# A transformer block in twelve slots a step: another order of PE's program, and one copy on GpSimd for ScalarE

## The chip, the core and the metric

The kernel runs on one core of a Trainium2 chip. The metric is the device time of one execution in microseconds (us), the median of several. PE is TensorE (PEld its weight loads), DVE VectorE, ACT ScalarE, POOL GpSimd, and SP the queue that issues nearly all DMAs.

## The reference

x has 32 batches of 256 rows of 128 numbers, fp32. Each batch goes through attention and a tree of soft decisions, both with a residual:

```python
x = x + layernorm(attention(layernorm(x)))    # 16 heads of 8, causal, softmax, then w_o
x = x + layernorm(tree(layernorm(x)))
# tree: gate = sigmoid((x @ Wq.T) @ routers.T), 255 gates in 8 levels;
# leaf_prob = product of gate or 1 - gate along each path, 256 leaves;
# (leaf_prob @ leaf_values) @ Wout_w.T + Wout_b
```

## The kernel before

A batch is one unit of pipelining. A step of the outer loop (39 of them, `steps()`) is cut into 12 slots, and each stage of a batch has a time T counted in slots: it stands in slot T % 12, and works on the batch that entered T // 12 steps ago. So one step holds pieces of seven or eight batches. All five engines run the same two loops, over steps and slots, each with its own list of stages; within a slot the order of an engine's instructions is the order of the `if b:` blocks in its program. Semaphores order the engines among themselves. On each engine a waiting instruction holds those written behind it.

The stages of one batch that matter here:

- LN1 and XT (slot 9): xn is transposed by PE, ScalarE copies it to xT. QK (slot 11): two fp32 matmuls of 256 columns give Q and K in a PSUM bank.
- Q and K are split in three bf16 parts. ScalarE copies the high part (`hi`, L515), VectorE subtracts it (`rest`, L702, slot 0), ScalarE copies rest to the middle part (`mid`, L520, slot 1), VectorE subtracts again (`low`, L708, slot 2). SP writes all parts to DRAM (spill, slot 4) and reads them back in twelve transfers as stacks qs and kd (slot 7, L360 and L363).
- V (slot 7): sixteen small matmul passes, 64 columns of the array each.
- Scores, twice. For the row maximum, PE computes ten units of scores in banks smax0 and smax1 in turn (L795, `mask_max` and `max_scores`), in slots 4, 5, 6, 7, 8, 10, 11, 0, 1, 2 of a step, and VectorE reduces each (L740, L745 with L748, L752). Unit n waits until the maximum of unit n - 2 is taken (L985). For the softmax, PE computes ten other units in sexp0 and sexp1 in the same slots for another batch, and ScalarE takes the exponential (L612). The matmuls of both kinds are interleaved, bf16, in tiles of 64 x 64 of the array. **U0 to U9** stands below for such a block of PE in one slot: U0 in slot 4, U1 in 5, U2 in 6, U3 in 7, U4 in 8, U5 in 10, U6 in 11, U7 in 0, U8 in 1, U9 in 2.
- After the maximum of U9 VectorE splits the maxima in three parts (split, L766 to L773, slot 2). M (slot 5) transposes them, ScalarE copies them to mrows, SP adds them to qs as rows.
- PV0 to PV3 (slots 2, 5, 8, 11): probabilities times V, fp32, 32 columns of the array each. ScalarE copies the sum to oraw; O (slot 4) transposes it; VectorE takes the reciprocal of the denominators (L718) and multiplies (`onorm`, L780, slot 4); OT (slot 6) transposes onorm; Y (slot 8) multiplies by w_o; then LN2 and the residual x1.
- X1T (slot 0), Z (slot 3), the tree on VectorE (slots 4 to 7, L676 to L688), LPT (slot 10), RET (slot 2), LN4, residual and store.

The jobs of PE other than scores and PV share three PSUM banks, `misc[slot % 3]`; a job waits until the one before it in its bank has been read (L884 to L892). In a slot PE's order is: the job of the slot, the unit of scores, the PV piece.

So one step on PE reads, with slots in brackets: [0] X1T U7 [1] U8 [2] RET U9 PV0 [3] Z [4] O U0 [5] M U1 PV1 [6] OT U2 [7] V U3 [8] Y U4 PV2 [9] XT [10] LPT U5 [11] QK U6 PV3.

Of the kernel before, what the change touches and what calls it, by code (L numbers as in the profile page):

```python
# [73 lines left out]
T_ORAW = 60  # L74
# [7 lines left out]
T_LN4_STATS, T_LN4_NORM, T_OUT, T_STORE = 86, 88, 88, 90  # L82

UNIT_SLOT = (0, 1, 2, 3, 4, 6, 7, 8, 9, 10)
MISC_JOBS = (J_XT, J_QK, J_V, J_M, J_O, J_OT, J_Y, J_X1T, J_Z, J_LPT, J_RET)
LAST = T_STORE // SLOTS
# [3 lines left out]
assert len({t % SLOTS for t in MISC_JOBS}) == len(MISC_JOBS)  # L90

# [69 lines left out]
def sandwich_kernel(nc, x, w_qkv, w_o, Wq, routers, leaf_keys, leaf_values, Wout_w, Wout_b, out):  # L161
# [3 lines left out]
    with ExitStack() as ctx:  # L165
# [207 lines left out]
        def _(pool):  # L373
# [38 lines left out]
            for st in steps():  # L412
                for slot in range(SLOTS):
# [32 lines left out]
        def _(act):  # L446
# [45 lines left out]
            for st in steps():  # L492
                for slot in range(SLOTS):
# [16 lines left out]
                    b = st.batch(slot, J_QK)  # L510
                    if b:
                        act.wait_ge(qk_ps, b.count(1, 1))
                        if b.has(2):
                            act.wait_ge(spilled[b.two], b.turns_of(2, 16, 2))
                        copy(parts[b.two][:, 0::3, :], misc[slot % MISC_BANKS][:, :].rearrange("p (a n) -> p a n", a=2)  # L515
                             ).then_inc(hi_ready, 1)
# [8 lines left out]
                    b = st.batch(slot, J_V)  # L525
                    if b:
                        act.wait_ge(v_ps, b.count(1, 1))
                        if b.has(4):
                            act.wait_ge(pv_ps, b.count(4, -12))
                        else:  # L530
                            act.wait_ge(buffers_set, 1)
                        for ab in range(2):
                            rows = slice(64 - 64 * ab, 128 - 64 * ab)
                            last = copy(vaug[b.four][rows, :, :, 16 * ab:16 * ab + DK],
                                        misc[slot % MISC_BANKS][rows, 0:256].rearrange("p (s h d) -> p s h d", s=STRIPS, d=DK))
                        last.then_inc(v_ready, 1)
                    b = st.batch(slot, J_M)
                    if b:
                        act.wait_ge(m_ps, b.count(1, 1))
                        if b.has(2):  # L540
                            act.wait_ge(mrows_in[b.two], b.turns_of(2, 32, 2))
                        copy(mrows[b.two][:, :], m_view(slot)).then_inc(mrows_ready, 1)
                    b = st.batch(slot, T_ORAW)
                    if b:
                        act.wait_ge(pv_ps, b.count(4, 4))
                        if b.has(2):
                            act.wait_ge(o_ps, b.count(1, -1))
                        copy(oraw[b.two][:, :], pvps[:, :]).then_inc(oraw_ready, 1)
# [44 lines left out]
                    b = st.batch(slot, J_RET)  # L593
                    if b:
                        act.wait_ge(ret_ps, b.count(1, 1))
# [20 lines left out]
        def _(dve):  # L616
# [73 lines left out]
            for st in steps():  # L690
                for slot in range(SLOTS):
# [5 lines left out]
                    if b:  # L697

                        dve.wait_ge(hi_ready, b.count(1, 1))
                        if b.has(2):  # L700
                            dve.wait_ge(lo_ready, b.count(1, -1))
# [91 lines left out]
        def _(pe):  # L793
# [83 lines left out]
            for st in steps():  # L877
                for slot in range(SLOTS):
# [61 lines left out]
                    if b:  # L940
                        pe.wait_ge(oT_ready, b.count(1, 1))
                        if not b.has(1):
                            pe.wait_ge(w_ready, 2)
# [105 lines left out]
```

## Time and profile before

| | |
|---|---|
| median of 3 runs | 517.07 us (516.78 to 519.6) |
| profiled execution | 515.97 us, span 514.2 us |
| PE busy | 466.1 us, 91% |
| ACT busy | 428.3 us, 83% |
| DVE busy | 417.5 us, 81% |
| POOL busy | 182.7 us, 36% |
| maxima on DVE, L740, L745, L748, L752 | 687, 553, 283, 684 ns each |
| exponentials on ACT, L612 | 320 of 597 ns |
| mean granted clock of PE | 0.96 of full |

The span is the time from the first to the last instruction; the rest of the execution's time lies around it. A matmul is recorded once for each pass, and an fp32 one has two records. In the timeline, neighbouring instructions of one form are merged in a row with their count; a row shows the start in us, the time taken, the engine, the line and the tiles, and in brackets the idle time before it with what ended it. PE's instructions overlap, so that the time from one start to the next says what a piece costs, not the time taken.

### The profile page before, as it was taken

The page shows a single profiled execution, that of the slowest core. Times are in us where ns is not written, and L with a number is a line of the kernel's source. Part 1 is how long each engine was busy: PE and PEld are TensorE (multiplying, and loading weights), DVE is VectorE, ACT ScalarE, POOL GpSimd, SP SyncE. Part 2 cuts the span into 40 slices and gives each one's busy share as a digit, 9 for nine tenths or more (in the row PEclk, how much of TensorE's full clock was granted, in tenths as well). Part 3 has the DMA queues.
Part 4 walks back from the last instruction along what each step waited for, and adds up shares of the span by engine and source line. Part 5 has one row for each costly group of instructions (what it writes and reads, how often), then busy time and mean ns, then how long its engine had stood idle before and what let it go on. Part 6 is the DMA issues. An engine that isn't in the chain of part 4 may idle for free.

```text
span 514.2 us, 23649 instructions
## 1 busy us (share of the span) xinstructions
PE 466.1 (91%) x9075; PEld 326.2 (63%) x9075; DVE 417.5 (81%) x1468; ACT 428.3 (83%) x1226; POOL 182.7 (36%) x402
## 2 busy tenths in 40 slices
PE   3468889999999999999999999999999999989952
PEld 2345556767676677767667776766677676666641
DVE  2576778899999998898888999999899999876432
ACT  2324788999999999999999999999999999978852
POOL 7100022443344433434434433444334343223341
PEclk9976899999999999999999999999999999999976
DMA  2243333333433333333333343334443343310000
GB/s 82 88 118 105 98 103 103 99 107 100 113 107 113 116 116 99 100 116 109 108 112 114 108 109 105 111 108 116 118 113 92 105 104 106 96 44 15 12 11 20
DMA packets 59586, 49.11 MB, mean 96 GB/s; under 512 B 11090, under 2 KB 53330, under 8 KB 59474
## 3 DMA queue, kind: packets, MB, share of 16 engines
q1 hardware_dynamic: 58480, 47.14, 31.6%
q8 instruction: 72, 1.18, 1.0%
q10 hardware_dynamic: 994, 0.46, 0.3%
q14 instruction: 40, 0.33, 0.2%
HBM read 30.02 MB, written 16.78 MB: 91 GB/s over the span
## 4 chain that ended last, share of the span: by engine, by line
PE 57%; SPq 14%; DVE 7%; issue 7%; ACT 6%; DMA 5%; POOL 3%; ACTq 1%; POOLq 0%; DVEq 0%
PE misc L795 20%; PE smax L795 14%; PE pvps L795 10%; SPq L360 6%; SPq L363 6%; DMA qs<-spill 5%; PE sexp L795 4%; PE misc L936 2%; PE misc L898 2%; SPq L347 1%; PE misc L952 1%; POOL rstd L402 1%; PE misc L928 1%; PE misc L965 1%; ACT probs L612 1%
## 5 line engine op out<-in xcount | busy, mean ns | idle before, releaser
L612 ACT ACTIVATE probs<-sexp 128x512 f32<-128x512 f32 x320 | 189.6, 597 | 5.4 <-PE sexp L795 4.7
L795 PE MATMUL smax<-kd,qs 48*64 48x256 bf16 (+3 forms) x2048 | 126.3, 234 | 0.0
L795 PE MATMUL sexp<-qs,kd 51*64 51x256 bf16 (+3 forms) x2048 | 124.3, 231 | 0.0
L795 PE MATMUL smax<-mask,identb 64*64 64x256 bf16 (+1 forms) x640 | 88.9, 275 | 12.7 <-DMA qs<-spill 8.8
L740 DVE TENSOR_REDUCE mx<-smax 128x2 f32<-128x512 f32 x128 | 87.6, 687 | 15.7 <-PE smax L795 14.4
L795 PE MATMUL pvps<-probs,vaug 128*32 128x256 f32 (+3 forms) x2048 | 96.7, 307 | 0.0
L402 POOL TENSOR_TENSOR rstd<-vare,neghalf 128x2 f32<-128x2 f32 x128 | 89.1, 696 | 10.0
L795 PE MATMUL sexp<-identb,mask 64*64 64x256 bf16 (+1 forms) x640 | 87.9, 271 | 0.0
L795 PEld LDWEIGHTS smax<-kd,qs 48*64 48x64 bf16 x2048 | 87.6, 109 | 0.4
L795 PEld LDWEIGHTS sexp<-qs,kd 51*64 51x64 bf16 x2048 | 86.5, 108 | 0.0
L745 DVE TENSOR_REDUCE mx<-smax 128x2 f32<-128x384 f32 x128 | 70.8, 553 | 8.0 <-PE smax L795 8.0
L795 PEld LDWEIGHTS smax<-mask,identb 64*64 64x64 bf16 x640 | 34.6, 105 | 60.1 <-DVE mx L740 14.8
L399 POOL TENSOR_TENSOR vare<-msq,eps 128x2 f32<-128x2 f32 x64 | 13.6, 212 | 152.5 <-ACT square L483 152.5
L795 PEld LDWEIGHTS pvps<-probs,vaug 128*32 128x32 f32 x2048 | 51.1, 109 | 23.1 <-issue 10.5
L399 POOL TENSOR_TENSOR vare<-mv,eps 128x2 f32<-128x2 f32 x64 | 12.6, 198 | 124.5 <-DVE mv L666 124.5
L682 DVE SCALAR_TENSOR_TENSOR tree<-u,tree 128x4 f32<-128x4 f32 (+2 forms) x192 | 42.9, 223 | 3.6
L752 DVE TENSOR_REDUCE mx<-smax 128x4 f32<-128x512 f32 x64 | 43.8, 684 | 1.9 <-PE smax L795 1.9
L583 ACT ACTIVATE u<-misc,rstd 128x256 f32<-128x256 f32 x64 | 26.9, 471 | 19.2 <-PE misc L795 19.2
L686 DVE SCALAR_TENSOR_TENSOR tree<-u,tree 128x4 f32<-128x4 f32 (+2 forms) x192 | 40.4, 211 | 0.0
L795 PE MATMUL misc<-xT,wqk 128*128 128x256 f32 x128 | 38.4, 426 | 2.0 <-ACT xT L448 2.0
L483 ACT ACTIVATE square<-misc 128x128 f32<-128x128 f32 x128 | 33.9, 275 | 5.9 <-PE misc L795 5.8
L500 ACT ACTIVATE xn<-xin,nmr,rstd 128x128 f32<-128x128 f32 x64 | 28.1, 494 | 12.3 <-POOL nmr L409 12.3
(110 smaller groups left out, 989.2 us busy)
## 6 DMA issues: line engine op xcount, KB each, us to landing
spill<-parts SPq DMA_DIRECT2D x32, 384.0 KB, 2.9
kd<-spill SPq DMA_DIRECT2D x64, 96.0 KB
qs<-spill SPq DMA_DIRECT2D x64, 96.0 KB
xin<-in_L_attn_x_dram SPq DMA_DIRECT2D x32, 128.0 KB, 2.6
kd<-spill SPq DMA_DIRECT2D x64, 64.0 KB
qs<-spill SPq DMA_DIRECT2D x64, 64.0 KB
out_dram<-outb SPq DMA_DIRECT2D x32, 128.0 KB, 2.0
kd<-spill SPq DMA_DIRECT2D x64, 32.0 KB
```

Of the source, the lines that this page charges most:

```text
L360: sp.dma_start(kd[b.four][rows, :, :].rearrange("p h t -> p (h t)"), rows_of[ab, :, 3 + part:4 + part, :].broadcast_to([DK, n, PAIRS * 256 ...
L363: sp.dma_start(qs[b.four][rows, :, :].rearrange("p h t -> p (h t)"), rows_of[ab, :, 0:n, :]).then_inc(stacked[b.four], 16)
L402: nc.gpsimd.tensor_tensor(rstd[k][two][:, :], vare[k][two][:, :], neghalf[:, :], ALU.pow).then_inc(step, 1)
L483: nc.scalar.activation(square[:, k // 2, b.two, t, :], src[:, 128 * t:128 * t + 128], ACT.Square, scale=float(D) ** -0.5, accum_out=msq[k] ...
L500: nc.scalar.activation(xn[b.two][:, t, :], xin[b.eight][:, t, :], ACT.Identity, bias=nmr[b.two][:, t:t + 1], scale=rstd[0][b.two][:, t:t + ...
L612: nc.scalar.activation(probs[b.two][:, n, :], sexp[n % 2][:, :], ACT.Exp, scale=float(DK) ** -0.5).then_inc(exp_done, 1)
L682: nc.vector.scalar_tensor_tensor(out=L[:, :, 2 * n:4 * n:2], in0=U[:, :, n - 1:2 * n - 1], scalar=1.0, in1=L[:, :, n:2 * n], op0=ALU.subtr ...
L686: nc.vector.scalar_tensor_tensor(out=dst, in0=U[:, :, n - 1:2 * n - 1], scalar=1.0, in1=L[:, :, n:2 * n], op0=ALU.add, op1=ALU.mult).then_ ...
L740: nc.vector.tensor_reduce(mx[b.two][:, first:first + 2, 3], S.rearrange("p (h t) -> p h t", h=2), AX_X, ALU.max).then_inc(max_done, 1)
L745: nc.vector.tensor_reduce(mx[b.two][:, first:first + 2, 2], S.rearrange("p (h t) -> p h t", h=2)[:, :, 0:192], AX_X, ALU.max)
L752: nc.vector.tensor_reduce(mx[b.two][:, first:first + 4, 1], S.rearrange("p (h t) -> p h t", h=4), AX_X, ALU.max).then_inc(max_done, 1)
L795: return nc.tensor.matmul(dst, lhsT, rhs, start=start, stop=stop, skip_group_check=True)
```

## The change

Four jobs leave the head of their slot on PE: M goes to the slot before, ahead of its unit (AHEAD); V behind the unit of its slot (MIDDLE); RET and QK to the end of their slot, behind unit and PV piece (END). PE's step then reads: [0] X1T U7 [1] U8 [2] U9 PV0 RET [3] Z [4] O M U0 [5] U1 PV1 [6] OT U2 [7] U3 V [8] Y U4 PV2 [9] XT [10] LPT U5 [11] U6 PV3 QK.

The other engines follow: on ScalarE the copies of V, oraw, hi and RET stand behind the exponential of their slot (in this order), and the copy of mrows ahead of that of slot 4; on VectorE rest stands behind the maximum of U7 in slot 0; the copy of mid is an instruction of GpSimd in slot 1. oraw is copied at the end of slot 11 (T_ORAW 59 for 60), and the end of a batch (LN4 norm, residual, store) comes one slot later, by which the store follows the stacking transfers in SP's slot 7.

```diff
-T_ORAW = 60
+T_ORAW = 59
...
-T_LN4_STATS, T_LN4_NORM, T_OUT, T_STORE = 86, 88, 88, 90
+T_LN4_STATS, T_LN4_NORM, T_OUT, T_STORE = 86, 89, 89, 91
...
+AHEAD, FRONT, MIDDLE, END = range(4)
+PLACE = {J_M: AHEAD, J_V: MIDDLE, J_RET: END, J_QK: END}
...
+def placed(st, slot, job, place):
+
+    return st.batch(slot, job) if PLACE.get(job, FRONT) == place else None
...
+                    b = st.batch(slot, T_QK_MID)
+                    if b:
+                        pool.wait_ge(rest_ready, b.count(1, 1))
+                        nc.gpsimd.tensor_copy(parts[b.two][:, 1::3, :], rest[b.two][:, :, :]).then_inc(mid_ready, 1)
...
-                    b = st.batch(slot, T_QK_MID)
-                    if b:
-                        act.wait_ge(rest_ready, b.count(1, 1))
-                        copy(parts[b.two][:, 1::3, :], rest[b.two][:, :, :]).then_inc(mid_ready, 1)
...
+                    b = st.batch(slot + 1, J_M) if slot + 1 < SLOTS else None
+                    if b:
+                        act.wait_ge(m_ps, b.count(1, 1))
...
+                        copy(mrows[b.two][:, :], m_view(slot + 1)).then_inc(mrows_ready, 1)
                     for n in range(UNITS):
                         b = st.batch(slot, T_EXP + UNIT_SLOT[n])
...
@@ def _(dve):
-                    b = st.batch(slot, T_QK_REST)
-                    if b:
-
-                        dve.wait_ge(hi_ready, b.count(1, 1))
...
+                    b = st.batch(slot, T_QK_REST)
+                    if b:
+
+                        dve.wait_ge(hi_ready, b.count(1, 1))
...
@@ def _(pe):
+            def misc_jobs(st, slot, place):
+
+                bank = misc[slot % MISC_BANKS]
+                if any(placed(st, slot, t, place) for t in MISC_JOBS):
...
+                b = placed(st, slot, J_XT, place)
...
             for st in steps():
                 for slot in range(SLOTS):
...
+                    misc_jobs(st, slot, FRONT)
+                    if slot + 1 < SLOTS:
+                        misc_jobs(st, slot + 1, AHEAD)
                     for n in range(UNITS):
...
+                    misc_jobs(st, slot, MIDDLE)
                     for j in range(4):
                         b = st.batch(slot, T_PV[j])
...
+                    misc_jobs(st, slot, END)
```

`misc_jobs` holds the same wait for the bank and the same blocks for the eleven jobs as L884 to L974.

## Rows read from the trace of the kernel before

**Rows 1.** Timeline, PE: transposes of xn, first and last of 27 steps.

```profile
71.61 0.44 PE L898 MATMUL misc<-ident,xn 128*128 128x128 f32 x2
...
432.62 0.44 PE L898 MATMUL misc<-ident,xn 128*128 128x128 f32 x2
```

**Rows 2.** Waits: waiter, releaser, us in total, times, longest.

```profile
PEld smax L795 <- DMA qs<-spill: 13.3, 19, 3.7
```

**Rows 3.** Timeline, PE, from OT through U7 to the next OT.

```profile
262.20 0.41 PE L936 MATMUL misc<-ident,onorm 128*128 128x128 f32 x2
...
263.01 0.69 PE L795 MATMUL misc<-wT,xT 128*64 128x64 f32 x16
263.62 0.30 PE L795 MATMUL smax<-mask,identb 64*64 64x256 bf16 x2
...
264.09 0.71 PE L795 MATMUL misc<-woc,oT 128*128 128x128 f32 x4
...
266.56 0.24 PE L795 MATMUL smax<-mask,identb 64*64 64x128 bf16 x2
...
267.02 1.10 PE L795 MATMUL misc<-xT,wqk 128*128 128x256 f32 x4
268.05 0.24 PE L795 MATMUL smax<-mask,identb 64*64 64x128 bf16 x2
...
268.45 0.86 PE L795 MATMUL pvps<-probs,vaug 128*32 128x192 f32 x24
269.25 0.44 PE L952 MATMUL misc<-ident,x 128*128 128x128 f32 x2
269.62 0.30 PE L795 MATMUL smax<-mask,identb 64*64 64x256 bf16 x2
...
269.98 0.28 PE L795 MATMUL smax<-mask,identb 64*64 64x256 bf16 x2
...
270.97 0.39 PE L795 MATMUL misc<-lva,lpT 128*128 128x128 f32 x2
271.19 0.39 PE L795 MATMUL misc<-lvb,lpT 128*128 128x128 f32 x2
271.51 0.30 PE L795 MATMUL smax<-mask,identb 64*64 64x256 bf16 x2
...
272.54 1.13 PE L795 MATMUL misc<-wg,x1T 128*128 128x256 f32 x4
273.50 0.60 PE L928 MATMUL misc<-ident,oraw 128*128 128x128 f32 x4
...
275.90 0.44 PE L936 MATMUL misc<-ident,onorm 128*128 128x128 f32 x2
```

**Rows 4.** Timeline, DVE: rest, maxima of U7 and U8, low, onorm, maximum of U1.

```profile
269.63 0.66 DVE L702 TENSOR_TENSOR rest<-misc,parts 128x512 f32<-128x512 f32 x1
270.26 0.56 DVE L745 TENSOR_REDUCE mx<-smax 128x2 f32<-128x384 f32 x1
...
270.93 0.55 DVE L745 TENSOR_REDUCE mx<-smax 128x2 f32<-128x384 f32 x1
...
271.59 0.68 DVE L708 TENSOR_TENSOR parts<-rest,parts 128x512 bf16<-128x512 f32 x1
...
275.32 0.42 DVE L780 TENSOR_TENSOR onorm<-misc,rden 128x256 f32<-128x256 f32 x1
...
276.08 0.69 DVE L740 TENSOR_REDUCE mx<-smax 128x2 f32<-128x512 f32 x1
```

**Rows 5.** POOL: two rows of the timeline, then two groups by line.

```profile
269.79 0.20 POOL L399 TENSOR_TENSOR vare<-mv,eps 128x2 f32<-128x2 f32 x1 [1.34 <-DVE mv L666]
270.07 0.70 POOL L402 TENSOR_TENSOR rstd<-vare,neghalf 128x2 f32<-128x2 f32 x1
...
L428 POOL TENSOR_TENSOR x<-xin,yn 128x256 f32<-128x256 f32 x32 | 23.3, 728 | 25.7 <-ACT yn L489 25.7
...
L419 POOL MEMSET kd<- 128x2048 bf16 x3 | 5.3, 1806 | 0.0
```

More of the change, by code:

```diff
@@ L524, in _ @@
                         copy_fused()
[L525 to L548, printed above, removed]
                     b = st.batch(slot, J_OT)
@@ L877, in _ @@
             for st in steps():
                 for slot in range(SLOTS):
-                    bank = misc[slot % MISC_BANKS]
                     if st.number == 1 and slot == 0:
@@ L883, in _ @@
                         fuse_weights()
-                    if any(st.batch(slot, t) for t in MISC_JOBS):
-                        for before in range(slot - MISC_BANKS, slot - SLOTS - 1, -MISC_BANKS):
-                            t = next((t for t in MISC_JOBS if (t - before) % SLOTS == 0), None)
-                            b = t and st.batch(before, t)
-                            if b:
-                                read, per, plus = misc_read[t]
-                                pe.wait_ge(read, b.count(per, plus))
-                                break
@@ L894, in _ @@
-                    b = st.batch(slot, J_XT)
-                    if b:
-                        pe.wait_ge(xn_ready, b.count(2, 2))
-                        for t in range(2):
-                            last = nc.tensor.transpose(bank[:, 128 * t:128 * t + 128], xn[b.two][:, t, :], ident[:, :])
-                        last.then_inc(xT_ps, 1)
-                    b = st.batch(slot, J_QK)
-                    if b:
-                        if not b.has(1):
-                            pe.wait_ge(wqkv_copied, 3)
-                        pe.wait_ge(xT_ready, b.count(1, 1))
-                        for j in range(2):
-                            last = mm(bank[:, 256 * j:256 * j + 256], wqk[:, j, :], xT[b.two][:, :], True, True)
-                        last.then_inc(qk_ps, 1)
@@ L932, in _ @@
-                    b = st.batch(slot, J_OT)
-                    if b:
-                        pe.wait_ge(onorm_ready, b.count(1, 1))
-                        for t in range(2):
-                            last = nc.tensor.transpose(bank[:, 128 * t:128 * t + 128],
-                                                       onorm[b.two][:, t, :, :].rearrange("p h d -> p (h d)"), ident[:, :])
-                        last.then_inc(oT_ps, 1)
-                    b = st.batch(slot, J_Y)
[L940 to L943, printed above, removed]
-                        for t in range(2):
-                            last = mm(bank[:, 128 * t:128 * t + 128], oT[b.two][:, 128 * t:128 * t + 128],
-                                      woc[:, :], True, True)
-                        last.then_inc(y_ps, 1)
@@ L961, in _ @@
-                    b = st.batch(slot, J_LPT)
-                    if b:
-                        pe.wait_ge(tree_step, b.count(TREE, TREE))
-                        for t in range(2):
-                            nc.tensor.transpose(bank[:, 256 * t:256 * t + 128], tree[b.two][:, t, HALF:2 * HALF], ident[:, :])
-                            last = nc.tensor.transpose(bank[:, 256 * t + 128:256 * t + 256], right[b.two][:, t, :], ident[:, :])
-                        last.then_inc(lpT_ps, 1)
-                    b = st.batch(slot, J_RET)
```

184 lines of the change are left out of this document (124 added, 60 removed).

## The prediction

> **What bounds the kernel now.** First I read the two first views of the page: PE 91% busy, ACT 83%, DVE 81%, and from the fourth slice to the thirty-sixth nothing changes. So one steady step repeats, and a number per step times the number of steps is the gain. Two transposes of xn 26 steps apart start at 71.61 and 432.62 us [rows 1]: 361.0 / 26 = 13.88 us a step. Next, the waits: PE's are small, and the one on the stacking DMA is 13.3 us in all, in 19 places [rows 2]. A busy PE alone does not say that PE decides, so I followed one step in the timelines, by what must precede what. In [rows 3] and [rows 4], with U7 for unit 7 and so on (U7 in slot 0 of a step, U9 in slot 2, U0 in slot 4):
> U7 starts on PE at 269.62; VectorE's maximum of it starts at 270.26, 0.64 later. From there VectorE works without a gap through the maxima of U7 and U8, the low part, the maximum of U9, the split, statistics, the reciprocal, the maximum of U0, to onorm at 275.32 (5.06 us), and the transpose of onorm (OT) starts on PE at 275.90 (0.58). From OT to the next U7 PE has its own program: 262.20 to 269.62, 7.42 us. The loop is 0.64 + 5.06 + 0.58 + 7.42 = 13.70 us, and it is closed. That is the floor; the 0.18 up to the mean of 13.88, 4.7 us over 26 steps, fits in those 13.3 us. The reader is to see that between U7 and OT VectorE decides and PE has slack, and from OT to U7 PE decides and VectorE has slack. A saving counts only on its own side of the loop.
>
> **What the new order of PE brings.** A change of the kind of matmul has a price: the last two pairs of RET's passes start 0.22 apart (270.97, 271.19) and the unit behind them 0.32 later (271.51), where U7 and U8, of one kind, follow each other with nothing between [rows 3]. So 0.10 us for a change out, about as much for one in.
> OT to U7, the side where PE counts, by groups of [rows 3]. Before: OT to V 0.81, V to U3 0.61, U3 to Y 0.47, Y to U5 2.47, which stays; U5 to QK 0.46, QK to U6 1.03, U6 and PV3 to X1T 1.20, X1T to U7 0.37. Sum 7.42. After: OT, then U2 and U3 back to back (0.36 for the first, as U7 to U8), so OT to V is 0.34 + 0.36 + 0.47 = 1.17 (the 0.34 is 0.81 less the 0.47 of a unit). V to Y stays 0.61, since V fills 64 columns of the array and Y all 128. That is 1.78 for 1.89 up to Y: 0.11 saved; if V and Y count as one kind, 0.21. In the other group, U5 to U6 without QK between is 0.31 (estimate: 0.40, such a unit up to PV3 (268.05 to 268.45), less one change), U6 with PV3 1.20, QK 0.96 (as Z between PV0 and O, 272.54 to 273.50), X1T 0.31 without its change in: 2.78 for 3.06, 0.28 saved. Together 0.39 to 0.41; I take 0.41.
> RET beside PV0 and Z saves three changes, some 0.30, and M beside O at most 0.2. Both lie between U7 and OT, where PE waits for VectorE anyway: nothing. Were VectorE out of the way they would count in full (second rival).
> The Trainium skill, TensorEngine Tiling (Array Packing), Key Properties, says that changing the tiling mode drains the TensorE. By that rule, and not by data type, V to Y (both fp32) keeps its change, and the saving is the lower of my two; the sum by the other reading would be 0.10 us a step less. The trace has fp32 neighbours that differ in tiling, but the rows quoted do not settle it.
>
> **What the new order of VectorE costs.** QK now follows PV3, so its result is there only just before X1T, and rest moves behind the maximum of U7. Today rest starts at 269.63 and ends where the maximum's data arrive: it fills a gap and costs nothing [rows 4]. Behind the maximum it stands in the gapless stretch: 270.26 - 269.63 = 0.63 us added. The cover is gone and nothing new lies in the gap.
> Then low waits for mid, which GpSimd makes from rest. Counted from the start of rest: low would be due after rest and the maximum of U8, 0.63 + 0.66 (270.93 to 271.59) = 1.29. Mid is there after rest's 0.66, a hand-over, its duration d, and another hand-over. A hand-over is 0.08 (269.79 + 0.20 to 270.07 on GpSimd [rows 5]). So low waits s = 0.82 + d - 1.29 = d - 0.47. No GpSimd copy is in the trace. From below: a memset of 2048 bf16 takes 1.81 us, a quarter is 0.45, so s = 0. From above: the addition of 256 elements takes 0.73 and a pair-sized one about 0.20; twice the 0.53 plus 0.20 is 1.26, so s = 0.79 [rows 5]. I take 0.73: that addition reads two inputs, 512 elements a partition as the copy does; s = 0.26. Queued behind low on VectorE are the maximum of U9 and the split, for which M waits on PE, and behind M all of U0.
> For the same price the skill (GPSIMD Engine Reference, Performance versus the Vector engine) measures 769 ns for 512 elements of a tight one-input loop. By that s would be 0.30, a microsecond over the run; no run here shows it.
> ScalarE loses a copy of 0.63 us a step. It has no place in the loop, so nothing is gained; it only pays for hi being later there. In GpSimd's order only the rstd of slot 2 is queued behind mid, and its squares come later now, with RET.
>
> **A new wait.** U2 and U3 now touch. U3 needs the bank of U1, so the maximum of U1 done. That one starts at 276.08 [rows 4], 0.18 after OT, takes 0.69, and a hand-over from VectorE to PE is 0.16 (onorm's end 275.32 + 0.42 to 275.90): OT + 1.03. Without V between, U3 could start at OT + 0.34 + 0.36 = OT + 0.70. PE stalls 0.33; I take 0.30, and 0.15 to 0.35 as its bounds. U9 too stands before the end of the maximum of U7, some 0.75 us, but on VectorE's side of the loop: nothing. In the queue of U9 also PV0, RET, Z and O are held, and all are still done before M.
>
> **The DMAs.** On SP the store of the output now comes behind the twelve stacking transfers instead of before them, so they are issued earlier by its place; the spill ahead of them follows low, 0.63 + 0.26 us later, but SP stood waiting for mrows behind it until now. With a longer step the stack has more time until U0. The excess of 0.18 over the floor may go. Bounds: 0 (stays) to -0.18; I take it as gone.
>
> **Sum.** 13.70 + 0.63 + 0.26 + 0.30 - 0.41 = 14.48 us a step, against a mean of 13.88: +0.60. Over the 26 steps between the two rows +15.6 us; of the five filling steps before, three have the full VectorE stretch, at half the price, +1; the draining steps have no QK, so 0. Together +17 us. The profiled execution had 514.2 us of span and 1.8 around it, 515.97 us, so 533 us. The median of the runs is 1.1 us above the profiled one: 534 us.
>
> **Rivals.**
> 1. The copy on GpSimd is at the dear end (1.26 us). For: two-input rows run at 2 ns an element. Against: it reads one input. s = 0.79: 15.01 a step, +1.13, 31 us with the filling steps: 548 us.
> 2. The other side: PE's program decides, as a floor. It needs rest not to lengthen VectorE's stretch, that is the maximum of U7 no longer waiting for PE at 0.64 and GpSimd hidden. Then the loop is 13.70 - 0.41 = 13.29, with the excess gone 0.59 less than now, 15 us: 502 us; if half of rest is hidden, 510. For: PE is the busiest engine, and 0.7 us or more of changes goes. Against: 270.26 is just 0.64 behind U7, so the maximum cannot be earlier. It decides once rest, s and the stall add to less than 0.41 + 0.18.
> 3. No difference: mid is hidden (s = 0), the stall before U3 is small and both savings are at their best: 13.70 + 0.63 + 0.10 - 0.51 = 13.92, the mean of now; 516 to 520 us.
> 4. The change does not do what it says: putting equal kinds together saves nothing on PE (each change is made up elsewhere). For: how two such units close up is shown only by one pair. 13.70 + 0.63 + 0.26 + 0.30 = 14.89, +1.01: 545 us.
>
> **Chances.** Forecast (loop by VectorE's longer stretch, 522 to 542) 0.60; rival 1 0.13; rival 4 0.07; rival 3 0.09; rival 2 0.11. About 0.5% is what a measurement of this kernel can tell from no change. Slower 0.60 + 0.13 + 0.07 less 0.01, which goes to no difference (a forecast that ends at its low end): 0.79; same 0.10; faster 0.11. The range of 8 in 10 takes in most of rivals 4 and 1 above and part of rival 3 below: 518 to 547. The likeliest case alone: 522 to 542.
>
> **What would show it.** Steps of 14.3 to 14.7 us between transposes of xn. On VectorE rest right behind the maximum of U7, with a gap before that maximum where rest stood, and a gap of about 0.26 before low, ended by GpSimd. A wait of PE before M or U0 of 0.5 us or more, and one of about 0.3 before the mask of U3, both ended by VectorE. QK to X1T near 0.96 and U5 to U6 near 0.31. Fewer waits on qs<-spill. Wrong it is if the maximum of U7 starts less than 0.6 us behind U7 on PE, if PE does not wait for VectorE around M, or if a step is under 13.9 us.

## The result, and the profile after

| | before | after |
|---|---|---|
| median | 517.85 us (516.78 to 519.6, 4 runs) | 528.66 us (526.98 to 529.5, 4 runs) |
| ratio | | 1.0211, 95% interval 1.0167 to 1.0255 |
| profiled execution | 515.97 us, span 514.2 | 529.25 us, span 527.5 |

The changed kernel is slower by 2.1%, some 11 us. The prediction was 534 us, 518 to 547. The page after, busy time and share of the span by engine:

```profile
PE 454.7 (86%) x9075; PEld 333.6 (63%) x9075; DVE 416.3 (79%) x1468; ACT 418.0 (79%) x1194; POOL 203.1 (39%) x434
```

PE has 11.4 us less work than the 466.1 before and the execution is 13.3 us longer: busy time left the busiest engine and did not shorten anything.

The length of a step: the transposes of xn in PE's timeline, the same two of 27 as in [rows 1].

```profile
74.09 0.44 PE L901 MATMUL misc<-ident,xn 128*128 128x128 f32 x2
...
445.31 0.44 PE L901 MATMUL misc<-ident,xn 128*128 128x128 f32 x2
```

371.22 / 26 = 14.28 us a step, where it was 13.88: +10.2 us of the 13.3. Of the rest +2.5 come in the first steps (74.09 against 71.61) and 0.6 behind the last. Most steps take 14.20 to 14.26 us.

PE's timeline through one step, from U7 to the next, which answers to [rows 3]:

```profile
263.86 0.30 PE L802 MATMUL smax<-mask,identb 64*64 64x256 bf16 x2
...
265.31 0.30 PE L802 MATMUL smax<-mask,identb 64*64 64x256 bf16 x2 [0.57 <-DVE mx L746]
...
268.24 0.60 PE L931 MATMUL misc<-ident,oraw 128*128 128x128 f32 x4
268.89 0.23 PE L923 MATMUL misc<-identb,mparts 128*96 128x128 bf16 x1
269.05 0.24 PE L802 MATMUL smax<-mask,identb 64*64 64x128 bf16 x2
...
270.82 0.41 PE L939 MATMUL misc<-ident,onorm 128*128 128x128 f32 x2 [0.23 <-DVE onorm L787]
271.16 0.30 PE L802 MATMUL smax<-mask,identb 64*64 64x256 bf16 x2
...
271.76 0.30 PE L802 MATMUL smax<-mask,identb 64*64 64x256 bf16 x2
...
272.22 0.69 PE L802 MATMUL misc<-wT,xT 128*64 128x64 f32 x16
272.84 0.71 PE L802 MATMUL misc<-woc,oT 128*128 128x128 f32 x4
...
275.31 0.24 PE L802 MATMUL smax<-mask,identb 64*64 64x128 bf16 x2
...
275.62 0.22 PE L802 MATMUL smax<-mask,identb 64*64 64x128 bf16 x2
...
276.79 1.13 PE L802 MATMUL misc<-xT,wqk 128*128 128x256 f32 x4
277.75 0.38 PE L955 MATMUL misc<-ident,x 128*128 128x128 f32 x2
278.06 0.30 PE L802 MATMUL smax<-mask,identb 64*64 64x256 bf16 x2
```

VectorE's in the same step, which answers to [rows 4] (L760 is rest, L706 low, L780 the end of the split, L787 onorm), and two rows of GpSimd's:

```profile
264.50 0.56 DVE L743 TENSOR_REDUCE mx<-smax 128x2 f32<-128x384 f32 x1 [0.31 <-PE smax L802]
...
265.17 0.68 DVE L760 TENSOR_TENSOR rest<-misc,parts 128x512 f32<-128x512 f32 x1
265.77 0.55 DVE L743 TENSOR_REDUCE mx<-smax 128x2 f32<-128x384 f32 x1
266.23 0.28 DVE L746 TENSOR_REDUCE mx<-smax 128x2 f32<-128x128 f32 x1
266.56 0.69 DVE L706 TENSOR_TENSOR parts<-rest,parts 128x512 bf16<-128x512 f32 x1
...
268.55 0.19 DVE L780 TENSOR_TENSOR mparts<-mrest,mparts 128x32 bf16<-128x32 f32 x1
...
269.66 0.69 DVE L738 TENSOR_REDUCE mx<-smax 128x2 f32<-128x512 f32 x1
270.26 0.41 DVE L787 TENSOR_TENSOR onorm<-misc,rden 128x256 f32<-128x256 f32 x1
...
271.03 0.68 DVE L738 TENSOR_REDUCE mx<-smax 128x2 f32<-128x512 f32 x1
```

```profile
265.92 0.61 POOL L430 CAST parts<-rest 128x512 bf16<-128x512 f32 x1 [0.67 <-DVE rest L760]
...
271.05 0.72 POOL L453 TENSOR_TENSOR outb<-x,retn 128x256 f32<-128x256 f32 x1
```

The loop as the prediction drew it, read again: U7 263.86 to its maximum 264.50, 0.64; to onorm 270.26, 5.76; to OT 270.82, 0.56; to the next U7 278.06, 7.24. Sum 14.20. Before it was 0.64 + 5.06 + 0.58 + 7.42 = 13.70. So 0.70 came in on VectorE's side and only 0.18 went on PE's. Rest stands right behind the maximum of U7, and in front of that maximum VectorE is now idle for 0.31 us, where rest used to fill the time ("[0.31 <-PE smax L802]").

The waits (waiter, releaser, us in total, times, longest), first one of the changed kernel, then the same one of the kernel before, where L748 is what is L746 now:

```profile
PEld smax L802 <- DVE mx L746: 22.6, 32, 0.7
```

```profile
PEld smax L795 <- DVE mx L748: 7.1, 25, 0.9
```

The wait on the stacking DMA [rows 2] has shrunk from 13.3 us in 19 places to one of 2.7. The wait for these maxima has grown from 7.1 us to 22.6: in each step U9, back to back with U8, now waits for the maximum of U7 ("[0.57 <-DVE mx L746]" at 265.31). It starts 1.09 us behind U8 (264.22), where U8 starts 0.36 behind U7, so 0.73 us of PE's time are new here.

### The profile page after: what moved, and what is told of

The parts are those of the page before. It is cut to its first block, busy times and chain, and to the rows that moved or that the text cites. A ratio compares the mean times of both kernels' runs of the same rounds, so it can differ in the third digit from the quotient of the medians.

```text
span 527.5 us, 23649 instructions
## 1 busy us (share of the span) xinstructions
PE 454.7 (86%) x9075; PEld 333.6 (63%) x9075; DVE 416.3 (79%) x1468; ACT 418.0 (79%) x1194; POOL 203.1 (39%) x434
## 4 chain that ended last, share of the span: by engine, by line
PE 48%; DVE 30%; issue 10%; POOL 6%; ACT 5%; ACTq 1%; DVEq 0%; POOLq 0%
PE misc L802 17%; PE smax L802 13%; PE pvps L802 8%; DVE mx L738 7%; DVE mx L750 4%; POOL parts L430 4%; DVE rest L760 3%; PE sexp L802 3%; PE misc L901 2%; DVE onorm L787 2%; DVE mx L746 2%; DVE tree L693 2%; DVE stats L667 1%; DVE mv L673 1%; PE misc L955 1%
## 5 line engine op out<-in xcount | busy, mean ns | idle before, releaser
L588 ACT ACTIVATE probs<-sexp 128x512 f32<-128x512 f32 x320 | 180.9, 601 | 12.8 <-PE sexp L802 8.4
L802 PE MATMUL smax<-kd,qs 48*64 48x256 bf16 (+3 forms) x2048 | 120.9, 235 | 0.0
L802 PE MATMUL sexp<-qs,kd 51*64 51x256 bf16 (+3 forms) x2048 | 117.7, 231 | 0.0
L802 PE MATMUL smax<-mask,identb 64*64 64x256 bf16 (+1 forms) x640 | 88.1, 272 | 25.0 <-DVE mx L746 17.3
L802 PE MATMUL pvps<-probs,vaug 128*32 128x256 f32 (+3 forms) x2048 | 97.4, 308 | 0.0
L409 POOL TENSOR_TENSOR rstd<-vare,neghalf 128x2 f32<-128x2 f32 x128 | 90.6, 708 | 10.0
L802 PEld LDWEIGHTS smax<-kd,qs 48*64 48x64 bf16 x2048 | 88.1, 110 | 0.6
L802 PE MATMUL sexp<-identb,mask 64*64 64x256 bf16 (+1 forms) x640 | 86.6, 267 | 0.6 <-ACT probs L588 0.6
L802 PEld LDWEIGHTS sexp<-qs,kd 51*64 51x64 bf16 x2048 | 86.7, 108 | 0.0
L802 PEld LDWEIGHTS smax<-mask,identb 64*64 64x64 bf16 x640 | 35.0, 106 | 60.0 <-DVE mx L746 22.6
L802 PEld LDWEIGHTS pvps<-probs,vaug 128*32 128x32 f32 x2048 | 51.5, 110 | 23.1 <-issue 12.5
L689 DVE SCALAR_TENSOR_TENSOR tree<-u,tree 128x4 f32<-128x4 f32 (+2 forms) x192 | 41.6, 217 | 3.6
L802 PE MATMUL misc<-xT,wqk 128*128 128x256 f32 x128 | 39.0, 430 | 1.1 <-ACT xT L459 1.1
L430 POOL CAST parts<-rest 128x512 bf16<-128x512 f32 x32 | 19.6, 611 | 51.0 <-DVE rest L760 51.0
L693 DVE SCALAR_TENSOR_TENSOR tree<-u,tree 128x4 f32<-128x4 f32 (+2 forms) x192 | 38.3, 200 | 0.0
```

Of the source, the lines that this page charges most:

```text
L409: nc.gpsimd.tensor_tensor(rstd[k][two][:, :], vare[k][two][:, :], neghalf[:, :], ALU.pow).then_inc(step, 1)
L430: nc.gpsimd.tensor_copy(parts[b.two][:, 1::3, :], rest[b.two][:, :, :]).then_inc(mid_ready, 1)
L588: nc.scalar.activation(probs[b.two][:, n, :], sexp[n % 2][:, :], ACT.Exp, scale=float(DK) ** -0.5).then_inc(exp_done, 1)
L689: nc.vector.scalar_tensor_tensor(out=L[:, :, 2 * n:4 * n:2], in0=U[:, :, n - 1:2 * n - 1], scalar=1.0, in1=L[:, :, n:2 * n], op0=ALU.subtr ...
L693: nc.vector.scalar_tensor_tensor(out=dst, in0=U[:, :, n - 1:2 * n - 1], scalar=1.0, in1=L[:, :, n:2 * n], op0=ALU.add, op1=ALU.mult).then_ ...
L802: return nc.tensor.matmul(dst, lhsT, rhs, start=start, stop=stop, skip_group_check=True)
```

## The experiments

Ratios are to the kernel before on the same chip in the same hour, each with its 95% interval. "Step" is the length of most steps between transposes of xn; the mean is over the same 26.

| run | step, us | mean step | median, us | ratio |
|---|---|---|---|---|
| before | 13.65 to 13.85 | 13.885 | 517.85 | 1 |
| after | 14.23 | 14.278 | 528.66 | 1.0211 (1.0167 to 1.0255) |
| e1_mid_gpsimd | 13.98 | 14.079 | 517.13 | 0.9997 (0.9955 to 1.004) |
| e2_mid_scalar | 14.22 | 14.295 | 529.45 | 1.0244 (1.0177 to 1.0311) |
| e3_qk_front | 14.77 | 14.748 | 541.38 | 1.0477 (1.0407 to 1.0546) |
| e4_low_gpsimd | 13.96 and 14.58 | 14.214 | 529.18 | 1.0244 (1.0166 to 1.0321) |
| e5_rest_behind | 15.20 | 15.176 | 556.09 | 1.069 (1.0632 to 1.0747) |
| e6_qk_front_out8 | 14.23 | 14.233 | 526.29 | 1.0121 (1.0063 to 1.0179) |
| e8_ln1_out8 | 13.67 | 13.666 | 508.43 | 0.9783 (0.9708 to 0.9859) |
| e9_best | 13.66 | 13.625 | 507.42 | 0.9748 (0.9692 to 0.9804) |
| e10_v_front | 14.08 | 14.152 | 524.92 | 1.0093 (1.0062 to 1.0124) |
| e11_after_ln1_out8 | 14.20 | 14.192 | 527.35 | 1.0112 (1.0065 to 1.0158) |
| e12_m_front | 14.08 | 14.040 | 521.22 | 1.0022 (0.9987 to 1.0057) |
| e13_m_onorm | 13.73 | 13.700 | 510.4 | 0.9789 (0.9742 to 0.9837) |

Theory at the start: the loss is VectorE's longer stretch (rest, and low waiting for the middle copy) and the stall of U3. Rivals: GpSimd's copy is the loss; or the new order of PE is.

### One part alone: the copy on GpSimd, in the kernel before

```diff
 @block.scalar
-                    b = st.batch(slot, T_QK_MID)
-                    if b:
-                        act.wait_ge(rest_ready, b.count(1, 1))
-                        copy(parts[b.two][:, 1::3, :], rest[b.two][:, :, :]).then_inc(mid_ready, 1)
 @block.gpsimd
+                    b = st.batch(slot, T_QK_MID)
+                    if b:
+                        pool.wait_ge(rest_ready, b.count(1, 1))
+                        nc.gpsimd.tensor_copy(parts[b.two][:, 1::3, :], rest[b.two][:, :, :]).then_inc(mid_ready, 1)
```

> The kernel before with one part of the change alone: mid is copied by GpSimd in slot 1, PE's order and all else as before. My theory (the step is a loop of VectorE from U7 to OT and PE from OT to U7, and mid enters it only if low waits for it): rest ends 0.66 after its start, GpSimd is busy with rstd until about 1.15 us after U7, so mid is there at about 1.9 us after U7, and low is due at 1.97. Low waits 0 to 0.05 us: 13.70 to 13.75 us a step at the floor, time 514 to 519 us, the same as before. Rival A (the slowdown is GpSimd's copy, which is slower to hand over than ScalarE's): low waits 0.13 us or more here too, and the time is 3 us or more above before. Rival B (ScalarE's load matters): 2 us or more below before.

Ratio 0.9997: no difference. U7 to OT takes 6.27 us (272.54 to 278.81), as before, so low does not wait for the copy. But in the profiled execution (521.05 us, the longest of its ten) most steps take 13.98, where before they vary from 13.65 to 14.58, and this was not expected. GpSimd's and VectorE's rows in one timeline, right behind onorm:

```profile
264.58 0.73 POOL L446 TENSOR_TENSOR outb<-x,retn 128x256 f32<-128x256 f32 x1
264.72 0.61 DVE L682 SCALAR_TENSOR_TENSOR tree<-u,tree 128x4 f32<-128x4 f32 x1
```

A step of the tree that takes 0.16 us elsewhere takes 0.61 and ends with GpSimd's residual addition of the output (outb, L446), 265.33 against 265.31. With the copy in GpSimd's program this happens in 29 places. In the kernel before it happens in 16, 7.3 us more in all, at 109.78 us for one; 11 of them, 5.4 us, lie in the 26 steps. So the 0.18 us by which the old mean stands over its floor is not only the stacking DMA, to which the prediction gave all of it.

### The other part alone: the new order with the copy on ScalarE

```diff
 @block.gpsimd
-                        nc.gpsimd.tensor_copy(parts[b.two][:, 1::3, :], rest[b.two][:, :, :]).then_inc(mid_ready, 1)
 @block.scalar
+                        copy(parts[b.two][:, 1::3, :], rest[b.two][:, :, :]).then_inc(mid_ready, 1)
```

> The changed kernel with its other part alone: the copy of mid goes back to ScalarE (slot 1, ahead of the exponential), the new order of PE stays. My theory: low waits for a copy of 0.63 us as it did for one of 0.61, so 0.13 us again; but ScalarE now stands in slot 1 until rest is done, 2 us after U7, with the exponentials, the squares of RET and the copy that M's bank waits for behind it. Step 14.25 to 14.50 us at the floor (14.23 in the changed kernel), time 0 to 7 us above the changed kernel, 528 to 536. Rival (GpSimd's copy is the cost of the change): the step falls to 13.9 or less and the time to 520 or less.

14.22 us a step, ratio 1.0244, and its interval overlaps that of the full change: no difference can be told. VectorE's timeline, rest and low:

```profile
264.82 0.68 DVE L760 TENSOR_TENSOR rest<-misc,parts 128x512 f32<-128x512 f32 x1
...
266.19 0.69 DVE L706 TENSOR_TENSOR parts<-rest,parts 128x512 bf16<-128x512 f32 x1
```

From rest to low 1.37 us, in the changed kernel 265.17 to 266.56, 1.39. ScalarE's copy takes 0.63 us and GpSimd's 0.61. The order of PE and of rest is the whole loss; the engine of the copy is indifferent, and low waits the 0.1 us for ScalarE as well.

### QK back to the front of its slot

```diff
-PLACE = {J_M: AHEAD, J_V: MIDDLE, J_RET: END, J_QK: END}
+PLACE = {J_M: AHEAD, J_V: MIDDLE, J_RET: END}
```

with the high copy ahead of the exponentials and rest ahead of the maxima again.

> The changed kernel with QK back at the head of slot 11, its copy ahead of the exponential and rest ahead of the maximum of U7 as before. M, V and RET stay at their new places, mid on GpSimd. My theory: rest is in the gap before the maximum again, so VectorE's side of the loop is 6.28 us as before. But two units that touch wait for a maximum: U9 starts 1.45 us after U7 whatever VectorE does later, and with RET, Z, O and M behind it PE itself needs 6.4 to 6.5 us from U7 to OT; OT to U7 is 7.42 - 0.11 + 0.24 = 7.55. Floor 13.9 to 14.05, time 519 to 525. Rival (only rest's place counts, PE has slack from U7 to OT as in the prediction): 13.83, 516 to 519. Second rival (the cost is GpSimd or something else): stays at 14.2, 527 or more.

541.38 us, far from what was expected. Rest fills its gap again, but in each step the same meeting as above comes at a worse place. GpSimd, VectorE and PE in one timeline:

```profile
264.26 0.73 POOL L453 TENSOR_TENSOR outb<-x,retn 128x256 f32<-128x256 f32 x1
264.31 0.70 DVE L693 SCALAR_TENSOR_TENSOR tree<-u,tree 128x8 f32<-128x8 f32 x1
...
265.66 0.30 PE L802 MATMUL smax<-mask,identb 64*64 64x256 bf16 x2 [0.59 <-DVE mx L747]
```

The tree step is held 0.54 us, the maximum of U1 stands behind it, and U3 waits 0.59 us for that maximum. OT to U7 becomes 8.05 us, and U7 to OT, with U9 and RET as in the changed kernel, 6.72. The run says nothing on QK before the meeting is gone.

```diff
-T_LN4_STATS, T_LN4_NORM, T_OUT, T_STORE = 86, 89, 89, 91
+T_LN4_STATS, T_LN4_NORM, T_OUT, T_STORE = 86, 89, 92, 93
```

> The kernel of e3_qk_front (changed kernel, QK and rest back ahead) with the addition for the output (outb, GpSimd) moved behind the rstd of slot 8, and the store behind it. In e3_qk_front a tree step of VectorE that starts 0.05 us after outb takes 0.70 instead of 0.16 us in every step. Theory (VectorE's operations on two SBUF operands are held while GpSimd's long addition runs): with outb where VectorE has only maxima, that tree step takes 0.16, U3 starts 0.54 earlier, and the step falls from 14.77 to 14.2 to 14.3 us, time 526 to 531. What is left over the 13.70 are the stalls of units that touch. Rival (the tree step waits for something else, such as its own operand): 14.7 or more, 539 to 543.

With the addition three slots later one tree step is held in the whole run, and the step falls from 14.77 to 14.23: the meeting was the cause. That is the step of the changed kernel, though rest is off VectorE's stretch. In PE's timeline U7 to OT takes 6.72 us (264.47 to 271.19) instead of 6.96, with O to M at 0.44, and OT to U7 takes 7.51 instead of 7.24, since QK's changes of kind are back. So taking the 0.60 of rest away gives 0.24 and no more; something else than VectorE's queue then holds U7 to OT. The last experiments go after that.

### Low on GpSimd

VectorE's block of low is taken out, and GpSimd computes it right behind mid:

```diff
 @block.gpsimd
+                        pool.wait_ge(mid_ready, b.count(1, 1))
+                        nc.gpsimd.tensor_tensor(parts[b.two][:, 2::3, :], rest[b.two][:, :, :],
+                                                parts[b.two][:, 1::3, :], ALU.subtract).then_inc(lo_ready, 1)
```

> The changed kernel with low computed by GpSimd right behind mid, not by VectorE in slot 2. My theory: VectorE's stretch from the maximum of U7 to onorm loses 0.60 for low and its wait of 0.13, so 5.03 us for 5.76. Then PE decides from U7 to OT too, with U9 at 1.45 us after U7 and about 5.0 us from there to OT: 6.4 to 6.5 for 6.97. With 7.24 from OT to U7 the floor is 13.65 to 13.85, time 514 to 520: the whole loss of the change is gone with one VectorE instruction. Rival A (PE has slack there): 13.50, 511 or less. Rival B (VectorE's stretch does not set the step): stays within 2 us of the changed kernel. A subtraction of two 512-element operands on GpSimd should take 1.1 to 1.3 us, an estimate from its 0.73 for 256 elements.

Steps of 13.96 and 14.58 alternate, ratio 1.0244. GpSimd and VectorE in one timeline:

```profile
265.93 1.15 POOL L434 TENSOR_TENSOR parts<-rest,parts 128x512 bf16<-128x512 f32 x1
...
266.47 0.65 DVE L773 CAST mparts<-mx 128x32 bf16<-128x32 f32 x1
```

The subtraction of 512 elements takes 1.15 us on GpSimd, and the first operation of the split, 0.18 us as a rule, takes 0.65 and ends with it. What low leaves on VectorE, 0.60 us, is mostly paid back there. In the shorter steps U7 to OT takes 6.72 us (277.76 to 284.48) instead of 6.96, the same as in the run before this one: again the relief of VectorE gives 0.24 and no more. The longer steps are those in which outb holds a tree step (at 270.09, 0.71 us for 0.16): U3 then follows U2 after 1.14 us, not 0.60. Of the wait of low alone the run says little.

### Rest behind the maximum, in the kernel before

The block of `rest` moves behind the maxima, as in the change; all else is as before.

> The kernel before with one edit: rest stands behind the maximum of U7 in VectorE's slot 0, not ahead of it. PE's order, the engines of all copies and every time stay. My theory (VectorE's stretch from the maximum of U7 to OT is gapless, rest lay in the gap ahead of it): the stretch grows by rest's 0.60 and by a wait of low of about 0.13, and neither saving nor stall of PE's new order is there: 13.70 + 0.73 = 14.4 us a step, 0.5 us over the mean of before, time 528 to 533. Rival A (PE's own order made the change slow, rest's place is of no account): 13.9 or less, time within 3 us of before. Rival B (half and half): 521 to 526.

556.09 us, 15.20 a step: 1.5 us over the floor of before, and 0.73 was expected. PE's row of the first pass of RET:

```profile
264.13 0.49 PE L795 MATMUL misc<-lva,lpT 128*128 128x128 f32 x2 [1.17 <-DVE rest L753]
```

RET uses the PSUM bank of QK again and at the head of slot 2 waits 1.17 us until rest (263.39, 0.68 us) has read it; U9 and all behind it wait too (VectorE idles 0.39 us for U9). ScalarE stands 0.82 us before the copy of mid until rest is done. U7 to OT takes 7.51 us (262.08 to 269.59) where it took 6.28, so this side has +1.23. The other 0.27 are not the wait of RET: they lie from OT to U7 (7.69 for 7.42), where outb now holds a tree step in nearly every step (30 places, at 269.71 0.70 us for 0.16), as in the run with QK in front. I had priced rest by its own duration and left out who waits for its bank. Rest behind the maximum is bearable only with RET at the end of its slot, so these two edits of the change belong together.

### V back to the front of its slot

```diff
-PLACE = {J_M: AHEAD, J_V: MIDDLE, J_RET: END, J_QK: END}
+PLACE = {J_M: AHEAD, J_RET: END, J_QK: END}
```

> The changed kernel with V put back to the head of its slot (ahead of U3), and its copy on ScalarE back to its old place; all else as changed. Theory (the stall before U3 is a term of 0.24 us a step and the change of kind saved by V a term of 0.11): U2 to U3 comes out without a wait, OT to U7 is 7.24 - 0.24 + 0.11 = 7.11 us and the step 14.10 us, 3.4 us less over 26 steps: 525 us. Rival (the stall only stands in for work that comes anyway, another wait takes its place): the step stays at 14.23 us, 529 us. Third case (GpSimd's residual addition, or the tree, falls together with another VectorE operation in the moved pattern): over 14.3 us.

PE's timeline, OT and the next U7:

```profile
284.88 0.41 PE L939 MATMUL misc<-ident,onorm 128*128 128x128 f32 x2 [0.23 <-DVE onorm L787]
...
292.00 0.30 PE L802 MATMUL smax<-mask,identb 64*64 64x256 bf16 x2
```

OT to U7 takes 7.12 us, 7.11 expected, and the step 14.08: ratio 1.0093. V behind its unit saves a change of kind, 0.11 us, and costs the stall, 0.24. Of the four moves this one loses on its own side.

### What holds U7 to OT

In the kernel before, first, statistics and residual are moved:

```diff
-T_LN1_STATS, T_LN1_NORM = 3, 6
+T_LN1_STATS, T_LN1_NORM = -2, 6
-T_LN4_STATS, T_LN4_NORM, T_OUT, T_STORE = 86, 88, 88, 90
+T_LN4_STATS, T_LN4_NORM, T_OUT, T_STORE = 86, 88, 92, 93
```

(slot 10 instead of 3 for the first norm's statistics, with batch 0 done ahead of the loops).

> The kernel before with two moves that leave PE's order alone: the statistics of the first layer norm (0.39 + 0.29 us of VectorE in slot 3, inside its gapless stretch) go to slot 10 of the step before, where VectorE waits for PE and for x1; and the addition for the output goes behind the rstd of slot 8, away from the tree steps. Theory: VectorE's side of the loop falls from 6.28 by up to 0.68, and PE's own 6.20 from U7 to OT takes over: 13.54 to 13.65 us a step, with the 16 held tree steps of before gone; mean 13.6 for 13.88, time 507 to 511. Rival (PE alone sets the step already, VectorE's load is of no account): the floor stays at 13.68, time 514 or more.

508.43 us, one tree step held, so the excess over the floor is gone. But the floor itself only falls from 13.70 to 13.67, though VectorE's stretch has 0.68 us less work. PE's timeline, U7, O, U0, OT:

```profile
266.31 0.30 PE L800 MATMUL smax<-mask,identb 64*64 64x256 bf16 x2
...
270.20 0.60 PE L933 MATMUL misc<-ident,oraw 128*128 128x128 f32 x4
270.73 0.24 PE L800 MATMUL smax<-mask,identb 64*64 64x128 bf16 x2
...
272.57 0.41 PE L941 MATMUL misc<-ident,onorm 128*128 128x128 f32 x2
```

U7 to OT takes 6.26 us, where it took 6.28 before [rows 3]: O to U0 0.53 instead of 0.62, U0 to OT 1.84 instead of 1.78, since OT waits for onorm behind the maximum of U0. One step later in the kernel before (U7 at 283.31, OT at 289.58) these pieces are 0.53 and 1.85 already, and the side 6.27. So PE was full there too, but for some 0.1 us, and the slack that the prediction gave it does not exist. The same edit on the changed kernel:

> The changed kernel with the statistics of the first norm moved from slot 3 to slot 10 and the residual addition to slot 8, as in the run that did this to the kernel before. It takes 0.68 us out of VectorE's stretch between the maximum of U7 and onorm. Theory (VectorE alone sets U7 to OT; PE has slack there): the step falls by 0.68 to 13.55 us, 511 us. Rival (RET at the end of slot 2 makes PE the bound there as soon as VectorE is shorter: U7 to O takes 4.38 us since U9 waits for the maximum of U7 first and RET comes behind it, O to M 0.44 without a wait, M to U0 0.16, U0 to OT 1.78, 6.76 in all; with 7.24 from OT to U7 14.00 us): the step falls by 0.23 only, 523 us. In either case U5 to U6 may take up to 0.25 us more, because the statistics stand ahead of a maximum there (13.80 or 14.25 us then, 517 or 530 us).

14.20 us a step: next to nothing, ratio 1.0112. Neither the theory (13.55) nor the rival (14.00) gave this. PE's timeline (U7, O, M, OT), then VectorE's row that ends the split:

```profile
261.44 0.30 PE L807 MATMUL smax<-mask,identb 64*64 64x256 bf16 x2
...
265.86 0.60 PE L936 MATMUL misc<-ident,oraw 128*128 128x128 f32 x4
266.50 0.23 PE L928 MATMUL misc<-identb,mparts 128*96 128x128 bf16 x1
...
268.40 0.41 PE L944 MATMUL misc<-ident,onorm 128*128 128x128 f32 x2 [0.20 <-DVE onorm L792]
```

```profile
266.16 0.19 DVE L785 TENSOR_TENSOR mparts<-mrest,mparts 128x32 bf16<-128x32 f32 x1
```

The split ends at 266.35 (266.16 + 0.19), M starts at 266.50, U0 0.16 behind it, then the maximum of U0, onorm, OT: U7 to OT is 6.96 us as in the changed kernel (263.86 to 270.82), with 0.68 us less of work. O to M is 0.64 us, and 0.43 where M does not wait (in the last run below): M waits for the split. The statistics stand behind the split, so they are not in this chain. By moving M ahead of U0 the change made a second path, split to M to U0 to onorm, that is as long as VectorE's own queue (268.74, the end of the split, to 268.89, the start of M, in the changed kernel). To test it, M goes back behind U0:

```diff
-PLACE = {J_M: AHEAD, J_V: MIDDLE, J_RET: END, J_QK: END}
+PLACE = {J_V: MIDDLE, J_RET: END, J_QK: END}
```

> The run with the first norm's statistics out of slot 3 and the residual addition in slot 8 on the changed kernel (14.20 us a step), with M put back to the head of slot 5, behind U0. Theory (M ahead of U0 ties U0 to VectorE: split, M, U0, maximum of U0, onorm, OT is a chain of its own, and it kept that run at 14.20): U0 no longer waits for the split, U0 starts 0.60 us behind O instead of 0.80, and the step is about 14.02 us, 523 us, where PE's own program with U9 held by the maximum of U7 (U7 to O 4.38, O to U0 0.60, U0 to OT 1.78, OT to U7 7.24: 14.00) is the floor. Rival (something else holds the step, not M): 14.20 us, 527 us.

PE's timeline, O, U0, OT and U7:

```profile
265.25 0.60 PE L936 MATMUL misc<-ident,oraw 128*128 128x128 f32 x4
265.78 0.24 PE L807 MATMUL smax<-mask,identb 64*64 64x128 bf16 x2
...
267.63 0.41 PE L944 MATMUL misc<-ident,onorm 128*128 128x128 f32 x2
...
274.86 0.30 PE L807 MATMUL smax<-mask,identb 64*64 64x256 bf16 x2
```

U0 follows O after 0.53 us instead of 0.80, the step is 14.08 (most of them 14.07 or 14.08) and the time 521.22 us, ratio 1.0022. The chain through M is shown. What is left is PE. e12_m_front and e8_ln1_out8 have the same relief of VectorE and differ in PE's order, piece by piece: U7 to O 4.46 (14.07 less the other three) against 3.89, O to U0 0.53 against 0.53, U0 to OT 1.85 against 1.84, OT to U7 7.23 against 7.41. The order saves 0.18 on one side and costs 0.57 on the other, because U9 waits 0.58 us for the maximum of U7, and RET, which used to fill that time, comes behind it. By mean step 14.04 against 13.67, by ratio 1.0022 against 0.9783.

### Towards a better kernel

The first of two tries, on the kernel before with statistics and residual moved: M AHEAD, QK MIDDLE (between U6 and PV3), onorm ahead of the maximum of U0; V and RET in front, the copy on ScalarE. In both tries the copy of oraw and the norm LN4 keep the times of the changed kernel (59 and 89), which the expectations do not say; what that is worth was not tested.

> A kernel made of what the loop says: the two moves of e8_ln1_out8; M ahead of U0 with O; QK between U6 and PV3, so that it leaves the gap for rest and saves one change of kind; V and RET at the head of their slots, so that the units about them don't touch; onorm ahead of the maximum of U0, so that OT does not wait for it; mid on ScalarE. Theory: PE alone sets the step. From its 13.54, M beside O and U0 beside U1 save about 0.25 from O to OT, QK's place about 0.15: 13.1 to 13.25 us a step, time 496 to 502. Rival A (closing U0 and U1 up brings a stall of U1 or U2 on a maximum or an exponential, as U3 had): 13.4 or more, 504 to 509. Rival B (hi comes too late for rest to be in the gap): 13.8 or more, 514 or more.

507.42 us, ratio 0.9748: better than both kernels, and short of what was expected. PE saves its changes, but U5 to U6 takes 0.56 instead of 0.31, since VectorE is now late with the maximum before (statistics stand in its way), and RET waits 0.24 us for rest to have read their bank.

The second leaves QK in front.

> The kernel before with the first norm's statistics in slot 10, the residual addition in slot 8, M ahead of U0, and onorm ahead of the maximum of U0 on VectorE; QK, V and RET stay at the head of their slots and the middle copy on ScalarE. Theory (with VectorE's stretch short, PE decides also between U7 and OT, so that moving M pays there): O to OT falls from 2.38 us of the run without the last two edits to 2.06, OT gets 0.03 longer, and the step falls from 13.67 to 13.38 us, 500 us. Rival 1 (VectorE, whose work is some 13 us a step, takes over): 13.5 to 13.67 us, 503 to 508 us. Rival 2 (M ahead of U0 waits for the split, as in the changed kernel): O to M over 0.44 us, the step at 13.5 us or more.

510.4 us. O to OT is 2.05 us as expected, with no wait of M, and yet the step is 13.73. PE's timeline, U5 and QK:

```profile
265.94 0.24 PE L807 MATMUL smax<-mask,identb 64*64 64x128 bf16 x2
...
266.74 1.10 PE L807 MATMUL misc<-xT,wqk 128*128 128x256 f32 x4 [0.28 <-ACT xT L456]
```

ScalarE works without a gap up to its copy of xT; PE reaches QK before that copy is done and waits for it: 0.80 us from U5 to QK where it was 0.45 in the run without M and onorm moved. 13.38 + 0.35 = 13.73.

## Why the prediction was right, point by point

- **The loop.** Its four pieces, read again, give the new step to 0.03 us. After the change VectorE decides from U7 to the end of the split; behind that its queue and the path over M and U0 are equally long. Steps of 14.3 to 14.7 were forecast; the mean is 14.28 and most are 14.23, just under it. But "PE has slack between U7 and OT" was wrong for the kernel before: e8 shows PE within 0.1 us of VectorE there.
- **Rest, +0.63.** +0.60 (265.17 to 265.77). The place was right. The statement that its removal from the gap costs only its duration held because RET moved too; alone it costs 1.23 us on its side of the loop (e5).
- **Low waits, +0.26.** This term was mis-sized: 0.13. The last part of U8's maximum starts at 266.23, and on VectorE the instruction behind such a part starts 0.20 later where it does not wait (264.97 to 265.17), so low was due at 266.43; it starts at 266.56. The copy takes 0.61 us, neither the 0.73 that I took from the two-input addition [rows 5] nor the 0.77 that stood beside it as a check; d - 0.47 = 0.14. It was also put down to GpSimd, and e2 shows the same wait with ScalarE.
- **The stall of U3, +0.30.** 0.24: U2 to U3 is 0.60 where two such units without a wait are 0.36 apart. e10 gives it back.
- **Fewer changes on PE, -0.41.** As predicted (its own rows gave 0.39; the 0.41 that it took is not derived): Y to U5 2.47, U5 to U6 0.31, QK to X1T 0.96, X1T to U7 0.31; V to Y 0.62, where V to the bf16 unit U3 was 0.61 before, so two fp32 neighbours of different tiling keep their change. Without the stall OT to U7 would be 7.00, 0.42 less than 7.42. By the Trainium skill, TensorEngine Tiling (Array Packing), Key Properties, changing the tiling mode drains the TensorE; the trace agrees with that reading, against data type.
- **The excess of 0.18.** 0.05 is left, so the size held and the reason only in part: the stacking waits went, and so did most of the held tree steps, 2 in the 26 steps for 11. In most steps outb now starts beside the maximum of U1 (271.05 and 271.03 in the rows above), which is not slowed; what moved it there was not tested.
- **M and RET, nothing; U9's wait, nothing.** This step failed, without touching the sum. On PE the moved RET costs 0.5 us: U7 to O went from 3.88 to 4.38, the saved changes of kind included, since U9 starts 0.73 us later behind U8 than it could. The prediction had that wait ("some 0.75 us") and put it at nothing. Its sign that PE has slack there, a wait of 0.5 us or more before M or U0, is not in the rows: O to M takes 0.65 us, and 0.43 without a wait. The 0.5 us are hidden only because VectorE's stretch grew by more: PE, with onorm behind the maximum of U0, would need 4.38 + 0.43 (O to M without a wait) + 0.16 + 1.77 = 6.74 of the 6.96 by itself. M ahead of U0 makes a third path, split, M, U0, onorm, as long as VectorE's queue. So between U7 and OT three paths lie within 0.25 us of each other: the statistics taken out (e11) leave 6.96, rest taken out (e6) 6.72.
- **The sum.** 0.60 + 0.13 + 0.24 - 0.41 is 0.56, and 13.70 + 0.56 = 14.26 against 14.20 to 14.23 read. The forecast was 0.22 more: +15.6 us over the 26 steps, and +10.2 came; for the profiled execution it said 533, and 529.25 came. The filling steps cost 2.5 where I had 1.
- **Rivals.** GpSimd dear: excluded by 0.61 and by e2. PE decides, 502 us: it does not, and the price was wrong too. With the statistics out of VectorE's stretch, PE's new order but for M gives 14.08 us a step (e12), slower than the 13.70 of before and not the 13.29 of the rival. No saving on PE: excluded by the rows above. No difference: no.

## What to carry to other kernels

Before moving an instruction on the busiest engine, draw the closed loop through the engines and ask on which side of it the instruction lies, and then whether what it releases (a bank, a maximum) is waited for by the piece that takes its place: grouping equal matmuls takes out the work that hid the latency of a consumer with two buffers. Price a moved operation by those who wait for its output and for the buffer that it reads, not by its duration. Where several paths are equally long, a saving on one of them shows nothing, and a single experiment misleads; take them out together.

## What the runs showed of the hardware that was not expected

GpSimd's addition outb (0.73 us) and its subtraction of 512 elements (1.15 us) hold VectorE operations on SBUF operands that start while they run: these end with them, tree steps after 0.61 to 0.70 us for 0.16, the cast of the split after 0.65 for 0.18. The maxima, which read PSUM, are not slowed (0.68 beside outb as elsewhere). Nor does a long GpSimd operation hold VectorE as such. Two rows of the kernel before, rstd on GpSimd and, within it, a subtraction of the split with two SBUF inputs:

```profile
272.71 0.69 POOL L402 TENSOR_TENSOR rstd<-vare,neghalf 128x2 f32<-128x2 f32 x1
...
273.13 0.19 DVE L768 TENSOR_TENSOR mrest<-mx,mparts 128x32 f32<-128x32 f32 x1
```

It takes its usual 0.19 us. In all the traces together 104 such subtractions lie within an rstd, and none is longer by more than 0.01.

The Trainium skill, SBUF — State Buffer, SBUF: two separate sides, has a port pair that GpSimd shares with VectorE operations that have two SBUF inputs or run in a two-port mode; whoever starts first holds it for the whole instruction, and the other is blocked until then. The rows of outb and of the subtraction of 512 elements agree, with up to 0.58 us of blocking; the rows of rstd, two elements a partition, do not, and no run here shows why.

In this kernel a change of GpSimd's timing by a few tenths decides whether such meetings happen in no step, in half of them, or in all: e3 and e6 are the same kernel with the addition at two places, and differ by 0.54 us a step.
